# A group's one-hot made by two compares of two blocks in place of one compare of four

## The chip, the core and the metric

The kernel runs on one core of a Trainium2 chip. The metric is the device time of one execution in microseconds (us). The engines are named as the profile names them: PE is TensorE (matmul), PEld its weight load, DVE is VectorE, ACT is ScalarE, POOL is GpSimd, SP is SyncE.

## The reference

A graph of 12500 nodes with 256 features and 200000 edges, sorted by destination, goes through two SAGE convolutions, a linear layer, a residual sum and a layer norm:

```
def _sage_conv(x, src, dst, W_l, b_l, W_r):
    msgs = x[src]
    agg = jax.ops.segment_sum(msgs, dst, num_segments=N_NODES)
    deg = jax.ops.segment_sum(jnp.ones((src.shape[0],), x.dtype), dst, num_segments=N_NODES)
    mean = agg / jnp.maximum(deg, 1.0)[:, None]
    return mean @ W_l + b_l + x @ W_r
...
h = jax.nn.relu(_sage_conv(x, src, dst, W1_l, b1, W1_r))
h = jax.nn.relu(_sage_conv(h, src, dst, W2_l, b2, W2_r))
return h @ W3 + b3
...
x = _layernorm(x + _L0_gnn_ref(...), axis=-1)
```

## The kernel before, in words

The edges are cut into blocks of 128, and four blocks (GB) make a group. The first 348 blocks belong to five crowded windows of 125 nodes and are summed in a dense way, by counting edges into a matrix; the other 304 groups (NGG) of each of the two layers go the sparse way, and the change is there.

For each block of a sparse group POOL issues one indirect DMA (L445), which reads a column of source indices (`scol`, in SBUF) and fetches 128 rows of x, in the second layer of `z_dram`, into `ring`. The ring holds four groups (R), so POOL waits at the first and at the fourth block of a group until PE has used what lay there (`s_gr`). In all POOL issues 1216 such DMAs in a layer, in an order that is written out by the loops.

For each group DVE makes a one-hot of 128 edges by 125 nodes for each of the four blocks, in `mark_group`: it compares the int16 destinations `dcol` (each broadcast over 125 places) with an int16 `iota` (broadcast over the four blocks), and writes float32 into `oh`. This instruction, at L1014, is called the mark here. PE then multiplies the four one-hots with the four blocks of rows (`product`, L537) and waits ahead of the first for the mark (`s_oh`). DVE adds the product to the sums of the right window (`add_masked`, L971, two instructions). Its queue is in program order: mark of a group, then the sum of the group two before, then what else belongs to the stage.

In most of layer 0 DVE also prepares the dense counting: after every second group it copies counts out (L1105) and makes one-hots of edge blocks (`mark_blocks`) with one compare at L1064 (a TENSOR_TENSOR of two int16 inputs in SBUF, 128x256) and two at L1067 (TENSOR_SCALAR, 128x500) for each pair of blocks. PE multiplies these (L588), and the counts go to DRAM and come back as operands of the dense steps (L614). When a window of nodes is complete, `dense1` or `dense2` runs its small products.

Of the kernel before, what the change touches and what calls it, by code (L numbers as in the profile page):

```python
# [149 lines left out]
ALU = mybir.AluOpType  # L150
# [8 lines left out]
def build(nc, x, src, dst, W1l, b1, W1r, W2l, b2, W2r, W3, b3, c_f, c_s, c_win, c_node, x_turned, out):  # L159
# [5 lines left out]
    with ExitStack() as ctx:  # L165
# [6 lines left out]
        def sem(name):  # L172
            return ctx.enter_context(nc.semaphore(name))
# [105 lines left out]
        s_oh = [sem(f"s_oh{l}") for l in range(2)]  # L279
# [513 lines left out]
        def _(v):  # L793
# [82 lines left out]
            cols = dcol[:, G0 * GB - C0:NG * GB - C0].rearrange("p (g b) -> p g b", b=GB)  # L876
# [120 lines left out]
            def columns(i, nb):  # L997

                g = (ga, gb)[i % 2]
                blk = v.snap(g, min_val=0, max_val=(NGG - 2) * 4) + (G0 * GB - C0 + (4 if i in (1, 2) else 0))  # L1000
                return dcol[:, bass.ds(blk, nb)].unsqueeze(2).to_broadcast([P, nb, WN])

            def marks(i, nb):
                return ohf[:, i * OH:i * OH + nb * WN].rearrange("p (b n) -> p b n", n=WN)

            def places(off, nb):
                return iota[:, bass.ds(v.snap(off, min_val=1, max_val=WN) + (CJ + FN), WN)].unsqueeze(1).to_broadcast(
                    [P, nb, WN])

            def mark_group(l, i, nb, off):  # L1010
                cv = v.snap(c, min_val=1, max_val=NGG + 1)
                to, cols, at = marks(i, nb), columns(i, nb), places(off, nb)
                v.wait_ge(s_mm[l], cv)
                v.tensor_tensor(to, cols, at, ALU.is_equal).then_inc(s_oh[l], 1)  # L1014

            def later_pass(l, i, nb, k, w, off):
                v.reg_add(extra, extra, 1)
# [21 lines left out]
            def group(l, i, nb, builds=False):  # L1039
                w, off, passes, _ = row_of(i)  # L1040
                with v.If(v.snap(unit) < v.snap(passes)):
                    with v.Fori(1, v.snap(passes, min_val=1, max_val=NW)) as k:
                        later_pass(l, i, nb, k, w, off)
                mark_group(l, i, nb, off)
                if i == 0:
                    four_rows(back, gb)
                if i == 3:
                    v.reg_add(ga, ga, 8)
                    four_rows(front, ga)
                if builds:  # L1050
                    chunk_row()
                add_product(l, i, *(behind[i] if i < 2 else row_of(i - 2)[0:2]))
                if i >= 2:
                    for to, word in zip(behind[i - 2], row_of(i)[0:2]):
                        v.reg_mov(to, word)
                if i == 3:
                    v.reg_add(gb, gb, -8)
                    turn_banks()
# [392 lines left out]
```

## Time and profile before

| | before |
|---|---|
| median of 3 runs | 3229.39 us (3220.55 to 3232.63) |
| the profiled execution's own time | 3230.69 us |
| its span, first to last instruction | 3228.9 us |
| POOL busy | 2375.1 us (74% of the span), 2439 instructions |
| PE busy | 2512.9 us (78%) |
| DVE busy | 1485.1 us (46%), 3552 instructions |
| ACT busy | 477.1 us (15%) |

Busy time is the sum of the durations of an engine's instructions; register, branch, semaphore and DMA-issuing instructions are not counted, except that POOL's indirect DMAs are, since POOL itself prepares them. What is idle can be a wait or the short set-up between two instructions, which the profile calls "issue".

### The profile page before, as it was taken

How to read it: one execution, taken by the hardware profiler on the slowest of the kernel's cores; microseconds unless marked ns; L12 is line 12 of the kernel's file. 1: busy time of each engine (PE TensorE's matmuls, PEld its weight loads, DVE VectorE, ACT ScalarE, POOL GpSimd, SP SyncE). 2: the span in 40 equal slices, each digit the busy share in tenths (PEclk: the TensorE clock that was granted, in tenths of full speed). 3: DMA queues.
4: the chain of work that ended last, by engine and by line, in shares of the span. 5: the costliest groups of instructions: out<-in, count | busy, mean ns of one | idle time of the engine just before them, and what ended most of it. 6: DMA issues, size and time to landing. Idle time of an engine off the chain costs nothing.

```text
span 3228.9 us, 55769 instructions
## 1 busy us (share of the span) xinstructions
PE 2512.9 (78%) x11463; PEld 2051.5 (64%) x11464; DVE 1485.1 (46%) x3552; ACT 477.1 (15%) x1511; POOL 2375.1 (74%) x2439
## 2 busy tenths in 40 slices
PE   4787788888888888687756677878877878878866
PEld 3545576677677677576644556767766757757755
DVE  6777656665655655433333333333333333333332
ACT  2001000100101100010101121112112212212113
POOL 4757777777777777777747777777777777777775
PEclk8989999999999999899978889988889989989888
DMA  4435687777687687777745667657757757757743
GB/s 125 131 111 163 203 253 234 207 242 250 192 250 247 196 255 250 242 221 218 226 150 179 188 188 221 212 169 225 217 177 228 223 168 228 223 167 223 229 127 109
DMA packets 497280, 651.35 MB, mean 202 GB/s; under 512 B 185323, under 2 KB 415630, under 8 KB 493964
## 3 DMA queue, kind: packets, MB, share of 16 engines
q0 software_dynamic: 116736, 318.92, 32.6%
q1 hardware_dynamic: 298224, 254.51, 25.4%
q10 hardware_dynamic: 82204, 76.83, 7.8%
q14 instruction: 98, 0.80, 0.1%
q8 instruction: 18, 0.29, 0.0%
HBM read 579.62 MB, written 70.41 MB: 201 GB/s over the span
## 4 chain that ended last, share of the span: by engine, by line
POOL 35%; PE 23%; issue 19%; DVEq 8%; DMA 8%; DVE 5%; ACT 1%; PEld 0%; SPq 0%; PEldq 0%; ACTq 0%; POOLq 0%
POOL ring L445 35%; PE ps L537 13%; DMA ring<-z_rows,scol 4%; PE ps L614 4%; DMA ring<-in_x,scol 2%; PE psY L663 2%; DVEq L991 2%; DVE acc L971 1%; PE psB L588 1%; DVE oh L1067 1%; PE psY L647 1%; DVE oh L1014 1%; PE psY L692 1%; PE psT L707 1%; DVEq L971 1%
## 5 line engine op out<-in xcount | busy, mean ns | idle before, releaser
L537 PE MATMUL ps<-ring,oh 128*125 128x257 f32 (+1 forms) x4864 | 1335.4, 424 | 564.1 <-DMA ring<-z_rows,scol 251.2
L445 POOL DMA_INDIRECT ring<-in_x,scol x1216 | 1192.1, 980 | 426.2 <-issue 356.8
L537 PEld LDWEIGHTS ps<-ring,oh 128*125 128x125 f32 x4864 | 973.1, 208 | 823.7 <-issue 670.2
L445 POOL DMA_INDIRECT ring<-z_rows,scol x1216 | 1182.4, 972 | 400.9 <-issue 355.6
L971 DVE SCALAR_TENSOR_TENSOR acc<-ps,cf,acc x1224 | 536.1, 480 | 678.6 <-PE ps L537 463.8
L1014 DVE TENSOR_TENSOR oh<-dcol,iota 128x500 f32 x608 | 414.4, 682 | 303.2 <-issue 210.2
L614 PE MATMUL ps<-scratch 128*125 128x257 f32 (+1 forms) x2000 | 498.8, 398 | 11.8 <-DMA scratch<-counts 8.3
L614 PEld LDWEIGHTS ps<-scratch 128*125 128x125 f32 x2000 | 471.0, 297 | 40.6 <-DMA scratch<-counts 8.7
L1370 ACT ACTIVATE work<-psT,b2c 128x125 f32<-128x125 f32 x200 | 62.0, 362 | 1193.3 <-PE psT L711 1193.3
L588 PE MATMUL psB<-oh 128*128 (+1 forms) x546 | 166.0, 402 | 77.7 <-DVE oh L1067 70.8
L1329 ACT COPY work<-psY 125x256 f32<-125x256 f32 x100 | 37.2, 372 | 1264.3 <-PE psY L647 1264.3
L1121 DVE TENSOR_TENSOR acc<-ps,acc 125x256 f32 (+2 forms) x100 | 42.6, 426 | 358.1 <-PE ps L614 345.6
L663 PEld LDWEIGHTS psY<-work,w 128*128 128x128 f32 x1600 | 202.2, 198 | 7.7 <-issue 1.2
L1067 DVE TENSOR_SCALAR oh<-iota,cf,key 128x500 int16 (+1 forms) x546 | 202.2, 412 | 0.0
L663 PE MATMUL psY<-work,w 128*128 128x125 f32 (+1 forms) x1600 | 201.2, 281 | 0.9 <-issue 0.9
L588 PEld LDWEIGHTS psB<-oh 128*128 (+1 forms) x546 | 50.7, 98 | 174.4 <-issue 147.5
L647 PE MATMUL psY<-w,hT 128*125 128x256 f32 x400 | 114.5, 412 | 16.8 <-issue 14.6
L707 PE MATMUL psT<-hT,w 128*128 x800 | 121.6, 274 | 0.0
L1064 DVE TENSOR_TENSOR oh<-iota,key 128x256 int16 (+1 forms) x273 | 114.3, 419 | 10.9 <-PE psB L588 8.8
L707 PEld LDWEIGHTS psT<-hT,w 128*128 128x128 f32 x800 | 113.3, 192 | 6.0
L692 PE MATMUL psY<-w,work 128*125 128x256 f32 x400 | 112.2, 406 | 5.0 <-ACT work L1370 2.5
L1181 DVE RECIPROCAL rs<-sd 125x1 f32 (+1 forms) x100 | 16.4, 164 | 204.0 <-ACT sd L1395 178.0
(139 smaller groups left out, 1149.1 us busy)
## 6 DMA issues: line engine op xcount, KB each, us to landing
scratch<-counts SPq DMA_DIRECT2D x200, 312.5 KB
scratch<-in_x SPq DMA_DIRECT2D x114, 512.0 KB, 4.6
scratch<-z_rows SPq DMA_DIRECT2D x114, 512.0 KB, 4.0
counts<-scratch SPq DMA_DIRECT2D x25, 1250.0 KB
ring<-in_x,scol POOLq DMA_INDIRECT x1216
ring<-z_rows,scol POOLq DMA_INDIRECT x1216, 3.7
scratch<-in_x SPq DMA_DIRECT2D x114, 128.0 KB, 6.5
scratch<-z_rows SPq DMA_DIRECT2D x114, 128.0 KB, 4.6
```

The costliest lines, as they stand in the source:

```text
L445: pool.indirect_dma_start(ring[:, slot, b, 0:D], None, rows_dram, bass.IndirectOffsetOnAxis(scol[:, n - C0:n - C0 + 1], 0)).then_inc(rows[ ...
L537: mm = pe.matmul(psA[0:WN, bass.ds(bank, W)], oh[:, slot, b, :], ring[:, slot, b, 0:W], start=(b == 0), stop=(b == nb - 1))
L588: mm = pe.matmul(psB[:, 0:n], oh1[:, bass.ds(at, P)], oh1[:, bass.ds(at + P, n)], start=first and b == 0, stop=True, skip_group_check=True)
L614: mm = pe.matmul(psD[0:WN, 0:W], lin_a[:, q, :, :, k].rearrange("p f n -> p (f n)"), lin_x[:, q, k, 0:W], start=(q == 0 and k == 0), stop= ...
L647: mm = pe.matmul(psZ[0:WN, 0:D], hT[:, k * WN:(k + 1) * WN], w2[:, k, 0:D], start=(k == 0), stop=(k == 1))
L663: mm = pe.matmul(psH[:, m * WN:(m + 1) * WN], w1[:, a, k, m * P:(m + 1) * P], of, start=(a == 0 and k == 0), stop=(a == 1 and k == 1))
L692: pe.matmul(at, tT[:, k, :], w3[:, k, :], start=(k == 0), stop=False)
L707: pe.matmul(psT[:, m * WN:(m + 1) * WN], w2[:, k, D + m * P:D + (m + 1) * P], hT[:, bass.ds(q + k * WN, WN)], start=(k == 0), stop=False)
L971: ins = v.scalar_tensor_tensor(out=to, in0=psA[0:WN, bass.ds(bank, W)], scalar=mask[0:WN, bass.ds(k, 1)], in1=to, op0=ALU.mult, op1=ALU.add)
L1014: v.tensor_tensor(to, cols, at, ALU.is_equal).then_inc(s_oh[l], 1)
L1064: v.tensor_tensor(s[:, :, 0:P], iota[:, 0:P].unsqueeze(1).to_broadcast([P, 2, P]), key[:, 0, bass.ds(at, 2)].unsqueeze(2).to_broadcast([P, ...
L1067: ins = v.tensor_scalar(s[:, b, P:P + n], iota[:, table:table + n], base, key[:, 1, bass.ds(at + b, 1)], ALU.add, ALU.is_equal)
```

## The change

`mark_group` issues two compares where it issued one. The first covers blocks 0 and 1, the second blocks 2 and 3, with the same inputs and the same output tile. The semaphore `s_oh` that PE waits for is raised by the second.

```
             def mark_group(l, i, nb, off):
                 cv = v.snap(c, min_val=1, max_val=NGG + 1)
                 to, cols, at = marks(i, nb), columns(i, nb), places(off, nb)
+                h = nb // 2
                 v.wait_ge(s_mm[l], cv)
-                v.tensor_tensor(to, cols, at, ALU.is_equal).then_inc(s_oh[l], 1)
+                v.tensor_tensor(to[:, 0:h], cols[:, 0:h], at[:, 0:h], ALU.is_equal)
+                v.tensor_tensor(to[:, h:nb], cols[:, h:nb], at[:, h:nb], ALU.is_equal).then_inc(s_oh[l], 1)
```

DVE's program around the second mark of layer 0 stands like this before (ISA rows are instructions on DVE's sequencer that set registers; L977 and L971 are the sum of an earlier group):

```order
L1011 ISA
L1014 ISA
L1014 TENSOR_TENSOR oh<-dcol,iota 128x500
L977 ISA
L971 ISA x2
L971 SCALAR_TENSOR_TENSOR acc<-ps,cf,acc 125x257
```

And like this in the changed kernel, at the same place:

```order
L1011 ISA
L1015 ISA
L1015 TENSOR_TENSOR oh<-dcol,iota 128x250
L1016 ISA
L1016 TENSOR_TENSOR oh<-dcol,iota 128x250
L977 ISA
L971 ISA x2
L971 SCALAR_TENSOR_TENSOR acc<-ps,cf,acc 125x257
```

One sequencer instruction and one compare are added, the two compares are neighbours in the queue, and nothing else changes its place. It is so at every mark; on the other engines no instruction is added or moved.

## Rows read from the trace of the kernel before

**Rows 1.** Groups by line, POOL: count, busy us, mean ns, idle before and its releasers.

```profile
L445 POOL DMA_INDIRECT ring<-in_x,scol x1216 | 1192.1, 980 | 426.2 <-issue 356.8 <-PE ps L537 63.3 <-ACT scol L1307 6.1
L445 POOL DMA_INDIRECT ring<-z_rows,scol x1216 | 1182.4, 972 | 400.9 <-issue 355.6 <-DMA z_rows<-work 30.7 <-PE ps L537 14.6
```

**Rows 2.** Line L445 by itself, layer 1: duration in ns, min/median/max.

```profile
L445 POOL DMA_INDIRECT ring<-z_rows,scol x1216: 942/946/1454, 1650.1 to 3201.8; - x174
```

**Rows 3.** POOL's waits from 30 to 240 us: total us, times, longest.

```profile
POOL ring L445 <- PE ps L537: 46.0, 8, 19.1
```

**Rows 4.** POOL's waits from 240 to 1600 us, same columns.

```profile
POOL ring L445 <- PE ps L537: 17.2, 36, 6.5
```

**Rows 5.** Timeline, two marks and the POOL issues beside them: start, us, instruction.

```profile
376.17 0.68 DVE L1014 TENSOR_TENSOR oh<-dcol,iota 128x500 f32 x1 [1.38 <-issue]
376.22 1.45 POOL L445 DMA_INDIRECT ring<-in_x,scol  x1 [0.30 <-issue]
...
3052.62 0.75 DVE L1014 TENSOR_TENSOR oh<-dcol,iota 128x500 f32 x1 [0.51 <-issue]
3052.67 0.95 POOL L445 DMA_INDIRECT ring<-z_rows,scol  x1 [0.30 <-issue]
```

**Rows 6.** Line L1014 by stretch: from:to, length, DVE busy us (count), then clock and DMA.

```profile
30.00:240.00 210.00, 24.46 (x36) 0.85 0.35 107
240.00:1645.00 1405.00, 182.47 (x268) 0.94 0.73 224
1645.00:3203.00 1558.00, 207.43 (x304) 0.89 0.64 197
```

**Rows 7.** Groups by line, DVE, columns as in the first group.

```profile
L971 DVE SCALAR_TENSOR_TENSOR acc<-ps,cf,acc x1224 | 536.1, 480 | 678.6 <-PE ps L537 463.8 <-issue 214.5
L1014 DVE TENSOR_TENSOR oh<-dcol,iota 128x500 f32 x608 | 414.4, 682 | 303.2 <-issue 210.2 <-PE ps L537 91.2
L1067 DVE TENSOR_SCALAR oh<-iota,cf,key 128x500 int16 (+1 forms) x546 | 202.2, 412 | 0.0
L1064 DVE TENSOR_TENSOR oh<-iota,key 128x256 int16 (+1 forms) x273 | 114.3, 419 | 10.9 <-PE psB L588 8.8 <-issue 1.4
```

**Rows 8.** Timeline, DVE alone, between 157 and 160 us.

```profile
157.55 0.68 DVE L1014 TENSOR_TENSOR oh<-dcol,iota 128x500 f32 x1 [1.01 <-issue]
158.15 0.87 DVE L971 SCALAR_TENSOR_TENSOR acc<-ps,cf,acc  x2
158.95 0.68 DVE L1014 TENSOR_TENSOR oh<-dcol,iota 128x500 f32 x1
```

**Rows 9.** Timeline, POOL issues beside counting compares that follow on each other.

```profile
747.59 0.41 DVE L1064 TENSOR_TENSOR oh<-iota,key 128x256 bf16<-128x256 int16 x1
747.65 1.18 POOL L445 DMA_INDIRECT ring<-in_x,scol  x1 [0.30 <-issue]
747.93 0.72 DVE L1067 TENSOR_SCALAR oh<-iota,cf,key 128x500 bf16<-128x500 int16 x2
...
152.28 0.72 DVE L1067 TENSOR_SCALAR oh<-iota,cf,key 128x500 bf16<-128x500 int16 x2
152.47 1.03 POOL L445 DMA_INDIRECT ring<-in_x,scol  x1 [0.30 <-issue]
```

**Rows 10.** Timeline, POOL issues where L1064 follows directly on L1067 (first, last).

```profile
254.03 0.73 DVE L1067 TENSOR_SCALAR oh<-iota,cf,key 128x500 bf16<-128x500 int16 x2
254.50 1.42 POOL L445 DMA_INDIRECT ring<-in_x,scol  x1 [0.30 <-issue]
254.67 0.42 DVE L1064 TENSOR_TENSOR oh<-iota,key 128x256 int16 x1
...
1205.12 0.72 DVE L1067 TENSOR_SCALAR oh<-iota,cf,key 128x500 bf16<-128x500 int16 x2
1205.65 1.34 POOL L445 DMA_INDIRECT ring<-in_x,scol  x1 [0.30 <-issue]
1205.76 0.42 DVE L1064 TENSOR_TENSOR oh<-iota,key 128x256 int16 x1
```

## The prediction

> **What bounds the kernel now.** I read the groups by line first. Busy shares name no winner (PE 78%, POOL 74%, DVE 46%), so I asked what ends the idle time of each engine. For POOL the answer is short [rows 1]: its 2432 issues take 1192.1 + 1182.4 us, and of the 827 us of idle time between them 712.4 us are "issue", the fixed pause of 0.30 us ahead of each one. What is left is real waiting: 77.9 us on PE, 30.7 us at the change of layer, 6.1 us at the start. Even the 77.9 us are mostly the same 0.30 us pauses under another name: from 240 to 1600 us there are 36 of them in 17.2 us, and one alone is 6.5 us [rows 4]. So after 240 us POOL goes from one issue to the next without a stop, and PE and DVE have room beside it. The time is: start, then 1216 issues, the change of layer, 1216 issues, tail. Before 240 us it is otherwise: POOL waits 46.0 us for free ring slots, of which one wait of 19.1 us is the set-up [rows 3]; the other 27 us mean that PE and DVE, with the counting on top, are slower there than POOL.
>
> Next I asked whether a POOL issue always takes the same. It does not: the median is 946 ns and the longest 1454 [rows 2], and the sums exceed 1216 x 0.946 = 1150.3 us by 41.8 us in layer 0 and by 32.1 us in layer 1 [rows 1]. Every one of these microseconds is on the path. The timeline shows where they come from [rows 5]. At 376.17 us a mark starts on DVE, 0.05 us ahead of a POOL issue, and the issue takes 1.45 us. The mark ends at 376.85, 0.63 us after the issue began, and the extra is 0.50 us: the issue is held until the mark ends, less 0.125 us. At 3052.62 the mark is as early within the rounding, and the other side wins: POOL takes its usual 0.95 and the mark takes 0.75. So whichever of the two is first keeps the other out, and a mark holds for its whole duration.
>
> From this the cost of a mark can be worked out. POOL issues start every 0.97 + 0.30 = 1.27 us. If a mark of 0.68 us falls at a chance place, it delays an issue that starts between 0.05 and 0.555 us after it, by 0.505 us falling to 0. The mean is 0.505² / 2 / 1.27 = 0.100 us for a mark. Layer 1, where no counting compares run, has 32.1 us on 304 marks [rows 1, 6], or 0.106: the marks explain nearly all of it.
>
> **The change part by part.** Removed: 608 compares of 500 elements at 682 ns. Added: 1216 of 250, and one register set-up for each group. The nearest row for a half is L1064, the same kind of instruction with 256 elements: 419 ns [rows 7]; I take 0.42.
>
> *DVE's own time.* Two neighbours overlap: the pair at L971 takes 0.87 us though each takes 0.48 [rows 7, 8], so the second starts 0.085 us before the first ends. Two halves then take 0.42 + 0.42 - 0.085 = 0.755, 0.075 us more than the mark. Without any overlap it would be 0.16 more. Where DVE only waits it is 0. After 240 us POOL's pace covers it: a later mark delays PE's product, and the ring hides that, since POOL hardly ever waits for a slot there [rows 4]. Without that cover it would be 608 x 0.075 = 46 us. Before 240 us there is no cover: in rows 8 a mark starts as the pair before it ends, so DVE has no gap to give. 36 marks lie there [rows 6]: 36 x 0.075 = 2.7 us, between 0 and 5.8. I take 3 us, all paid as longer waits of POOL. The next instruction behind a mark is the sum of an earlier group, and PE waits for that too, so the 3 us are the same ones.
>
> The Trainium skill speaks against the change here ("VectorE: DVE Perf Modes", the section on the TRN2 errata): SBUF sources cost a fixed latency per instruction, and a float32 tensor_tensor takes (N + 151) / 0.96 ns. By that, as an estimate, a half takes 418 ns, as the trace's 419 for 256 elements bears out. Two of them in full would make the 36 marks 5.5 us dearer; the overlapped pair in rows 8 makes it 2.7.
>
> *POOL's delays, 268 + 304 = 572 marks after 240 us.* A half of 0.42 us alone delays an issue that starts 0.05 to 0.295 us after it, by at most 0.245: in row 747.59 the L1064 compare ends 0.35 after the issue began and costs it 0.23, and the compare right behind it does not add [rows 9]. What matters is whether POOL gets in between the two halves. The trace shows three kinds of neighbours. After a TENSOR_TENSOR a TENSOR_SCALAR lets POOL in (747.65). Between two TENSOR_SCALAR too: the first ends 0.21 us into the issue at 152.47 and costs 0.085 [rows 9]. But where a TENSOR_TENSOR follows directly on a held issue, POOL stays out until that one ends as well: 1.42 us at 254.50, with the second compare ending at 255.09, and 1.34 at 1205.65 [rows 10]. I counted eight such meetings where the wait for the first compare alone was at or over 0.05 us; in seven, of which these are the first and last, POOL waited for both, and below 0.05 us it got in. The two halves are a TENSOR_TENSOR behind a TENSOR_TENSOR. What decides seems to be the second instruction, so I take the row that it is nearest to, rows 10.
>
> Then, with the second half starting 0.335 after the first: an issue that would wait 0.05 to 0.245 for the first half waits 0.335 longer. The areas are 0.245²/2 = 0.030 for each half, plus 0.195 x 0.335 = 0.065: 0.125 / 1.27 = 0.099 us a group, against 0.100 now. The gain of the shorter hold is given back by the second one: 572 x -0.001 = -1 us.
>
> *Sum.* 3230.7 - 1 + 3 = 3233 us against the profiled execution's 3230.69; this was 1.3 above the median of the runs, so 3232 for the median.
>
> **The rivals.**
> *A, POOL gets in between the halves.* For it: rows 9, and that in rows 10 the first compare is of another kind. Against it: rows 10 are the only ones in which a TENSOR_TENSOR follows. A group costs 2 x 0.030 / 1.27 = 0.047, and 572 x -0.053 = -30 us: 3204, as a median 3202. The Trainium skill would have it so ("SBUF — State Buffer", the section on who interferes with whom): a DVE instruction with two SBUF inputs and a GpSimd one that reads SBUF lock each other out for one instruction, the first to issue winning. Rows 5 agree on the hold, rows 10 do not on its end.
>
> *C, POOL stays out over both halves, gap and short waits included (slower).* One hold of 0.755: an issue 0.05 to 0.63 us after the start waits up to 0.58, 0.58²/2/1.27 = 0.132 us a group. 572 x 0.032 = 18 us, with the 3 us 3252, as a median 3250. It decides if the issues that start between 0.25 and 0.39 us after a mark wait too. Against it: those below 0.05 us of wait got in.
>
> *D, DVE's added work makes POOL wait after 240 us (slower).* It takes the ring's slack away: if the stretch without cover reached to all of layer 0's 304 marks, 304 x 0.075 = 23 us: 3252 as a median. Against it: rows 4.
>
> **How the numbers follow.** Forecast 0.57, A 0.28, C 0.10, D 0.05. The meetings are a matter of phase, and every change shifts it: one delay scatters by about 0.17 us, 572 of them by 0.17 x 24 = 4 us, so the forecast's own range is 3224 to 3241. The whole range takes in A with its scatter and leaves out C and D: 3197 to 3246. About 0.5%, 16 us, is what a measurement of this kernel tells from no change. A is faster by more in nearly all its scatter, the forecast is within, C and D are slower: 0.27, 0.60, 0.13.
>
> **What would show it.** Halves of about 0.42 us with starts 0.335 apart; POOL's longest issues still near 1.4 to 1.5 us, and its sum in layer 1 within some 5 us of 1182.4. If A holds, layer 1's sum falls to about 1165 and hardly any issue passes 1.20 us; if C, the sum rises to about 1192. POOL's waits for PE before 240 us should be some 3 us longer, and after 240 us unchanged; D would show new ones. The prediction is wrong if a TENSOR_TENSOR behind another does not take the hold again.

## The result: faster by 0.7%, and POOL does get in between the halves

| | before | after |
|---|---|---|
| median of 10 runs each | 3228.35 us (3220.55 to 3239.07) | 3205.36 us (3198.15 to 3212.0) |
| ratio, 95% interval | | 0.9932 [0.9917, 0.9946] |
| profiled execution, its span | 3230.69, 3228.9 us | 3211.59, 3209.8 us |

The time moved where no change was forecast. It is near what rival A would give (3202 us), not the forecast (3232 us, own range 3224 to 3241). It lies in the whole range of 3197 to 3246 only because that took in A.

The groups by line, POOL and DVE, of the changed kernel (count, busy us, mean ns, idle before and its releasers) answer to [rows 1] and [rows 7]:

```profile
L445 POOL DMA_INDIRECT ring<-in_x,scol x1216 | 1178.2, 969 | 432.0 <-issue 350.4 <-PE ps L537 75.4 <-ACT scol L1309 6.1
L445 POOL DMA_INDIRECT ring<-z_rows,scol x1216 | 1163.7, 957 | 407.5 <-issue 359.5 <-DMA z_rows<-work 31.4 <-PE ps L537 16.6
...
L1015 DVE TENSOR_TENSOR oh<-dcol,iota 128x250 f32 x608 | 257.7, 424 | 333.0 <-issue 266.5 <-PE ps L537 62.6
L1016 DVE TENSOR_TENSOR oh<-dcol,iota 128x250 f32 x608 | 252.5, 415 | 0.0
```

The issues became 13.9 us shorter in layer 0 and 18.7 us in layer 1, 32.6 us together; POOL's idle time ahead of them grew by 5.8 and 6.6 us, 12.4 together; after the last issue 1.1 us were added. That is -19.1 us, the difference of the two spans. The halves last 424 and 415 ns.

Line L445 by itself in layer 1 of the changed kernel (min/median/max in ns), against [rows 2]: the longest issue fell from 1454 to 1197 ns, the median stayed.

```profile
L445 POOL DMA_INDIRECT ring<-z_rows,scol x1216: 940/946/1197, 1642.8 to 3181.6; - x174
```

The timeline of the changed kernel (start, us, instruction) shows how, where a first half is ahead of an issue:

```profile
2236.87 0.42 DVE L1015 TENSOR_TENSOR oh<-dcol,iota 128x250 f32 x1 [1.08 <-PE ps L537]
2236.94 1.17 POOL L445 DMA_INDIRECT ring<-z_rows,scol  x1 [0.30 <-issue]
2237.20 0.41 DVE L1016 TENSOR_TENSOR oh<-dcol,iota 128x250 f32 x1
...
2346.77 0.42 DVE L1015 TENSOR_TENSOR oh<-dcol,iota 128x250 f32 x1 [12.91 <-issue]
2347.11 0.41 DVE L1016 TENSOR_TENSOR oh<-dcol,iota 128x250 f32 x1
...
2350.86 0.94 POOL L445 DMA_INDIRECT ring<-z_rows,scol  x1 [2.35 <-PE ps L537]
```

At 2236.94 the issue starts 0.07 us after the first half, which ends at 2237.29. Less 0.125 us that is a wait of 0.225, and 0.946 + 0.225 = 1.17, the row's own time: POOL waits for the first half and for nothing of the second, which ends at 2237.61 and would have made it 1.49. I call it a meeting where an issue starts while one compare runs, the next compare starts before that one ends, and the wait for the first, reckoned as above, is at least 0.05 us. Where POOL was first and the issue took its usual time, it isn't counted. In every other meeting the issue fits, within 0.03 us, either the wait for the first compare alone (POOL was let in) or the wait for both (POOL was held over both). In the changed kernel the halves have 90 meetings, and in all 90 POOL was let in after the first half. The second part of the fence belongs to a wait that the change also brought; it comes up below.

POOL's waits in the changed kernel from 30 to 240 us (total us, times, longest) are 2.5 us more than in [rows 3]:

```profile
POOL ring L445 <- PE ps L537: 48.5, 9, 19.1
```

Its waits from 240 to 1600 us, against [rows 4]:

```profile
POOL ring L445 <- PE ps L537: 21.4, 55, 2.2
```

Here 19 more of the pauses of 0.30 us (5.7 us) stand under this name, so real waiting did not grow in this stretch.

### The profile page after: what moved, and what is told of

Read it like the earlier page. It is cut to its first block, busy times and chain, and to the rows that moved or that the text cites. A ratio compares the mean times of both kernels' runs of the same rounds, so it can differ in the third digit from the quotient of the medians.

```text
span 3209.8 us, 56985 instructions
## 1 busy us (share of the span) xinstructions
PE 2502.1 (78%) x11463; PEld 2048.3 (64%) x11464; DVE 1535.8 (48%) x4160; ACT 477.1 (15%) x1511; POOL 2342.6 (73%) x2439
## 3 DMA queue, kind: packets, MB, share of 16 engines
q0 software_dynamic: 116736, 318.92, 32.6%
## 4 chain that ended last, share of the span: by engine, by line
POOL 34%; PE 23%; issue 21%; DMA 8%; DVEq 8%; DVE 6%; ACT 1%; PEld 0%; SPq 0%; ACTq 0%; PEldq 0%; POOLq 0%
POOL ring L445 34%; PE ps L537 13%; PE ps L614 4%; DMA ring<-z_rows,scol 4%; DMA ring<-in_x,scol 3%; PE psY L663 2%; DVE acc L971 1%; PE psB L588 1%; DVE oh L1069 1%; PE psY L647 1%; DVEq L991 1%; DVEq L1162 1%; DVEq L1034 1%; DVEq L982 1%; DVEq L971 1%
## 5 line engine op out<-in xcount | busy, mean ns | idle before, releaser
L445 POOL DMA_INDIRECT ring<-in_x,scol x1216 | 1178.2, 969 | 432.0 <-issue 350.4
L445 POOL DMA_INDIRECT ring<-z_rows,scol x1216 | 1163.7, 957 | 407.5 <-issue 359.5
L971 DVE SCALAR_TENSOR_TENSOR acc<-ps,cf,acc x1224 | 535.9, 480 | 644.3 <-PE ps L537 393.0
L1015 DVE TENSOR_TENSOR oh<-dcol,iota 128x250 f32 x608 | 257.7, 424 | 333.0 <-issue 266.5
L1016 DVE TENSOR_TENSOR oh<-dcol,iota 128x250 f32 x608 | 252.5, 415 | 0.0
```

What stands on the lines that cost most here:

```text
L445: pool.indirect_dma_start(ring[:, slot, b, 0:D], None, rows_dram, bass.IndirectOffsetOnAxis(scol[:, n - C0:n - C0 + 1], 0)).then_inc(rows[ ...
L971: ins = v.scalar_tensor_tensor(out=to, in0=psA[0:WN, bass.ds(bank, W)], scalar=mask[0:WN, bass.ds(k, 1)], in1=to, op0=ALU.mult, op1=ALU.add)
L1015: v.tensor_tensor(to[:, 0:h], cols[:, 0:h], at[:, 0:h], ALU.is_equal)
L1016: v.tensor_tensor(to[:, h:nb], cols[:, h:nb], at[:, h:nb], ALU.is_equal).then_inc(s_oh[l], 1)
```

## The experiments

The theory after the result: an instruction of DVE with two inputs in SBUF keeps POOL's issue out while it runs, POOL gets in between the two halves, and so each half holds for itself. The rival: the gain has nothing to do with the hold's length, but comes from what else the edit does to DVE's program (one more set-up, code in another place, marks that meet issues at another phase). And if the theory holds, what made rows 10 different?

### Is it the length of the hold?

**e1_four** makes four compares of one block.

```
-                v.tensor_tensor(to, cols, at, ALU.is_equal).then_inc(s_oh[l], 1)
+                for q in range(nb):
+                    ins = v.tensor_tensor(to[:, q:q + 1], cols[:, q:q + 1], at[:, q:q + 1], ALU.is_equal)
+                ins.then_inc(s_oh[l], 1)
```

> Four compares of one block each, in place of two of two blocks. Theory (each compare holds POOL out by itself, for its own length, and POOL gets in between neighbours): a compare of 125 elements takes about 0.29 us and can delay an issue by 0.29 - 0.175 = 0.115 us at most, on average 4 x 0.115^2 / 2 / 1.27 = 0.02 us a group. POOL's issues in layer 1 fall from 1163.7 us to about 1157, and after the first few hardly one is over 1.07 us. On DVE a group costs 0.15 us more, so the stretch before 240 us is some 4 to 5 us longer. If only these two count, the time is some 10 us below the changed kernel, about 3195. If the larger code stalls DVE at the ends of loops, as it seems to after the change, that is given back and the time stays at 3200 to 3212. Rival (the gain came from another phase between DVE and POOL, not from shorter holds): POOL's layer 1 sum stays within 5 us of 1163.7 or goes back towards 1182.

Measured 3247.24 us, ratio 1.0045 [1.0028, 1.0061]. Groups by line, POOL, of this kernel:

```profile
L445 POOL DMA_INDIRECT ring<-in_x,scol x1216 | 1170.5, 963 | 480.1 <-issue 351.2 <-PE ps L537 122.7 <-ACT scol L1309 6.1
L445 POOL DMA_INDIRECT ring<-z_rows,scol x1216 | 1159.4, 953 | 410.7 <-issue 354.9 <-DMA z_rows<-work 31.8 <-PE ps L537 24.0
```

The holds shrink further, as the theory has it (longest issue of layer 1 1082 ns), but in layer 0 POOL is idle 480.1 us in place of 426.2: it waits for PE, which waits for DVE. Four compares of 0.29 us are too much for DVE there. This is rival D's mechanism, at twice the number of compares. The time was missed; the holds were not.

**e2_pad** is the kernel before with two semaphore increments behind each mark, DVE's work without a shorter hold.

```
+                v.sem_inc(s_pad, 1)
+                v.sem_inc(s_pad, 1)
```

> The kernel before, one compare of four blocks, with two semaphore increments that nobody waits for behind each mark, so that DVE's program is longer by as many instructions as after the change. Theory (the change made DVE's loop of layer 1 too large to be kept, and DVE fetches code where the loop goes back): POOL's issues in layer 1 stay near 1182 us, DVE shows idle stretches of 5 to 12 us at the four ends of the window loop in layer 1, and POOL waits there for PE for 1 to 3 us: 3228 to 3238 us. Rival (the stalls belong to the compares themselves): no such stretches, 3228 us.

Measured 3249.89 us, 1.0059 [1.0039, 1.008], above the expected 3228 to 3238. The issues of layer 1 take 1182.5 us as in [rows 1], layer 0's 1195.9, and POOL's idle time is 9.7 and 5.2 us longer. So more instructions on DVE bring no gain, rather a loss.

**e3_psum_l1** keeps one compare of four blocks and lets it read the places, in layer 1 alone, from a copy in PSUM.

```
-            def places(off, nb):
+            def places(off, nb, l=0):
+                if l == 1:
+                    return psB[:, bass.ds(v.snap(off, min_val=1, max_val=WN), WN)].unsqueeze(1).to_broadcast([P, nb, WN])
...
+            link(v.tensor_copy(psB[:, 0:2 * WN], iota[:, CJ + FN:CJ + FN + 2 * WN]))
```

> The kernel before, one compare of four blocks, but in layer 1 the places 0 to 124 are read from a copy in PSUM (in the bank of the counts, which these inputs do not need in layer 1; the spare path for further crowded windows is given up there). Theory (a mark keeps POOL out because both of its inputs are in SBUF): the marks of layer 1 still take about 0.68 us but delay no issue; POOL's issues in layer 1 fall from 1182.4 to about 1151 us and none is over 1.05 us; the time falls by 25 to 31 us, to 3197 to 3204, if the ring has room for it. Layer 0 stays at 1192. Rival (the hold comes with the output or with the length of any DVE instruction): layer 1 stays at 1182 and the time at 3228.

Measured 3200.29 us, 0.9902 [0.9886, 0.9919]. Groups by line, POOL and DVE, layer 1 of this kernel:

```profile
L445 POOL DMA_INDIRECT ring<-z_rows,scol x1216 | 1153.3, 948 | 400.3 <-issue 359.5 <-DMA z_rows<-work 29.8 <-PE ps L537 11.0
...
L1016 DVE TENSOR_TENSOR oh<-dcol,psB 128x500 f32 x304 | 205.3, 675 | 117.5 <-issue 75.6 <-PE ps L537 41.6
```

The mark is as long as before (675 ns) and holds no one: the mean issue of layer 1 is 948 ns where the median is 949, so no excess is left. It is the second SBUF input that holds, and nearly all of layer 1's 32 us of excess were the marks'. The Trainium skill ("SBUF — State Buffer", section "Who interferes with whom") says that a DVE instruction with at most one SBUF input, outside its two-port modes, does not contend with GpSimd, and that one with two contends with a GpSimd instruction that reads SBUF. The trace agrees: the mean issue took 972 ns with two and takes 948 with one.

**e11_two_l1** makes halves in layer 1 only.

```
+                if l == 1:
+                    h = nb // 2
+                    v.tensor_tensor(to[:, 0:h], cols[:, 0:h], at[:, 0:h], ALU.is_equal)
+                    v.tensor_tensor(to[:, h:nb], cols[:, h:nb], at[:, h:nb], ALU.is_equal).then_inc(s_oh[l], 1)
```

> Two compares in layer 1 only, one in layer 0. POOL's issues: 1192 us in layer 0, 1164 in layer 1, so that the time falls by 16 to 18 us, to 3211 to 3215, if nothing is given back there. Theory (DVE fetches code at the ends of layer 1's window loop because of where the loop lies in the program): layer 0 has not grown, the loop starts where it did, and the stretches of 5 us are not there. Rival (because of the loop's length): they are there, POOL waits for PE for 1 to 3 us at them, and the time is 3215 to 3222.

Measured 3213.37 us against 3232.77, 0.9934 [0.9918, 0.9951], inside the expected 3211 to 3215. Groups by line, POOL, of this kernel:

```profile
L445 POOL DMA_INDIRECT ring<-in_x,scol x1216 | 1195.4, 983 | 421.2 <-issue 355.2 <-PE ps L537 60.0 <-ACT scol L1312 5.9
L445 POOL DMA_INDIRECT ring<-z_rows,scol x1216 | 1164.5, 958 | 400.4 <-issue 354.3 <-DMA z_rows<-work 30.0 <-PE ps L537 16.2
```

Within the intervals, half of the change gives the whole gain. Layer 1's sum falls as in the full change, and its idle time stays at 400.4 us as before, where the full change has 407.5. The 13.9 us that the full change saves in layer 0 meet 12.4 us of new idle time in the two layers.

### Where the rest of the gain went

After 240 us POOL has seven waits of over 1 us in the changed kernel: in layer 0 2.17, 1.43, 1.87 and, at its end, 5.51 us; and in layer 1 1.27 (2107 us), 2.35 (2351) and 3.20 (2596). Before there was one, of 6.55 us, in layer 0, and none in layer 1. The timeline above shows the one at 2350.86: DVE had stood still for 12.91 us ahead of the mark at 2346.77, put down to "issue", so no semaphore. It happens at each of the four returns of layer 1's loop over windows (2091, 2334, 2583, 2824 us), for 8.7 to 12.9 us, and the ring hides all but the three waits. DVE's waits ahead of marks from 1700 to 3150 us (total, times, longest) in the kernel before:

```profile
DVE oh L1014 <- issue: 63.9, 99, 1.4
```

The same waits in the changed kernel, 48 us more and the longest 12.9 us:

```profile
DVE oh L1015 <- issue: 112.0, 112, 12.9
```

The same in e11, which has none of it:

```profile
DVE oh L1016 <- issue: 69.0, 103, 1.3
```

The table of DMA queues has a second sign (packets, MB, share), the queue that the profile calls instruction, in the kernel before:

```profile
q14 instruction: 98, 0.80, 0.1%
```

And in the changed kernel:

```profile
q14 instruction: 119, 0.97, 0.1%
```

It has 98 packets in e11 too. Here, where DVE stands still, some 20 packets more come through this queue.

**e12_shift** is the kernel before with 56 increments, never run, in a branch ahead of layer 1. It moves the loop and changes nothing in it.

```
+            with v.If(1 < v.snap(unit)):
+                for _ in range(56):
+                    v.sem_inc(s_pad, 1)
```

> The kernel before, with 56 DVE instructions that are never executed ahead of layer 1, so that layer 1's code lies as far back as if layer 0 had two compares. Theory (place): DVE stands idle for 5 us and more at the four ends of the window loop in layer 1, POOL's issues take the same 1182 us, and the time is 0 to 5 us above the kernel before. Rival (length): no such stretches and the same time.

Measured 3240.05 us against 3232.77, 1.0013 [1.0, 1.0027], which is hardly told from no change. DVE's waits ahead of marks, as above, in e12:

```profile
DVE oh L1014 <- issue: 103.8, 106, 11.5
```

The stalls are there (2107, 2352, 2602, 2847 us), with 118 packets in the queue and waits of POOL of 2.41, 1.26 and 3.21 us, though the loop is as long as before, while e11's longer loop has none. So the place of the loop in the program decides, not its length alone: a side effect of code added ahead of it. e2's stalls lie at the same ends of the loop.

### What made rows 10 different?

Rows 10 were read as: a TENSOR_TENSOR behind a held issue takes the hold again. The halves show it doesn't. In rows 10 the first compare is a TENSOR_SCALAR, so I put one there.

**e4_ts_first** puts a TENSOR_SCALAR with immediates in place of the first half; **e5_ts_ptr** gives it two per-partition operands from SBUF; **e6_ts_ptr_key** gives e5's second compare the form of L1064 at 500 elements. The edit shown is e5's, against the changed kernel.

```
-                v.tensor_tensor(to[:, 0:h], cols[:, 0:h], at[:, 0:h], ALU.is_equal)
+                v.tensor_scalar(ohf[:, i * OH:i * OH + h * WN].bitcast(BF16), iota[:, 0:CJ], bs[:, 0:1], wt[:, 1:2],
+                                ALU.add, ALU.is_equal)
```

> The changed kernel with the first half replaced by a compare of the other kind, TENSOR_SCALAR over 500 int16 elements into bf16 as at L1067 before, written over blocks 0 and 1 of the one-hot; the one-hot of these two blocks is left out. Theory (rows 10 were a matter of the first instruction: only behind a TENSOR_SCALAR of that kind does a TENSOR_TENSOR keep POOL out again): layer 1 shows some 20 issues of 1.35 to 1.45 us, held until the second half ends, and its longest is no longer 1.20; POOL's sum there is about 1165 to 1170. Rival (what keeps POOL out in rows 10 belongs to the counting stage, its semaphores or its place in the program): in layer 1 no issue is over 1.20 us.

> As the run with a TENSOR_SCALAR for the first half, but with two per-partition operands read from SBUF, as at L1067 before; the one-hot of blocks 0 and 1 is left out again. Theory (a TENSOR_SCALAR with operands from SBUF, about 0.41 us, is what lets the compare behind it keep POOL out, as in rows 10): layer 1 shows some 15 to 25 issues of 1.30 to 1.43 us. Rival (it is the form of the second compare, or something else of the counting stage): the longest issue of layer 1 stays at 1.20 us.

> The same first instruction, and as the second a compare in the form of L1064 before: an int16 iota broadcast over two blocks against two float32 columns, written as bf16, here with 500 elements and about 0.68 us; the whole one-hot is left out. If the form of the second compare decides, layer 1 shows issues up to 1.7 us, held until the second compare ends though they began under the first. If the first instruction decides, both this run and the one before show held issues. If neither shows any, with the longest issue here at 1.45 us (the second compare alone), rows 10 are a matter of the counting stage and stay open.

Measured 3203.52 us, 0.9916 [0.9899, 0.9932] for e4. The others ran once each, e5 at 3212.76 us beside 3232.92 and e6 at 3249.51; in e6 the second compare lasts 670 ns, and layer 1's sum is 1195.8 us. With one TENSOR_SCALAR ahead POOL got in after it in 25 of 25 meetings in e4 (the longest issue of layer 1 is 1195 ns), in 39 of 40 in e5 and in 30 of 30 in e6. So one TENSOR_SCALAR ahead is not what made rows 10 different.

**e9_two_inc** and **e10_ts_ptr_inc** add a semaphore increment to the first instruction, as the counting compares have one: e9 to the changed kernel (its edit is shown), e10 to e5.

```
-                v.tensor_tensor(to[:, 0:h], cols[:, 0:h], at[:, 0:h], ALU.is_equal)
+                v.tensor_tensor(to[:, 0:h], cols[:, 0:h], at[:, 0:h], ALU.is_equal).then_inc(s_pad, 1)
```

> The changed kernel, with a semaphore increment on the first half too, which nobody waits for. In rows 10 the compare that came first raised a semaphore; in the change and in the runs so far the first of the two halves does not. Theory (a TENSOR_TENSOR keeps POOL out behind a compare that raises a semaphore): issues of 1.3 us and more appear in layer 1, some 40 to 50 of them with 0.335 us extra, and POOL's sum there goes back from 1164 to about 1180. Rival (the increment plays no part): the longest issue of layer 1 stays at 1.20 us and the sum at 1164 to 1168.

> The fifth run, a TENSOR_SCALAR with operands from SBUF ahead of the second half, and now with an increment on it, so that the first instruction is in all respects that of rows 10; the one-hot of blocks 0 and 1 is left out. Theory (kind and increment of the first instruction together decide): layer 1 shows issues of 1.30 to 1.43 us. Rival (it is the counting stage): longest 1.23 us as in the fifth run.

Measured 3212.88 us for e9 and 3199.21 for e10, one run each. POOL got in after the first half in 76 of 76 meetings in e9 and after one TENSOR_SCALAR in 33 of 34 in e10. The increment plays no part.

**e13_pair_l1** puts the counting stage's own pair into layer 1, **e14_key_const** takes the register offset out of the counting stage, **e15_tt_last** moves L1064 behind the two L1067 of its own pair of blocks. The edits of e13 and e14 are shown in part.

```
+                    v.tensor_scalar(ohf[:, i * OH:i * OH + h * WN].bitcast(BF16), iota[:, 0:CJ], bs[:, 0:1],
+                                    key[:, 1, bass.ds(kk + 1, 1)], ALU.add, ALU.is_equal).then_inc(s_pad, 1)
+                    v.tensor_tensor(m[:, :, 0:P], iota[:, 0:P].unsqueeze(1).to_broadcast([P, 2, P]),
+                                    key[:, 0, bass.ds(kk, 2)].unsqueeze(2).to_broadcast([P, 2, P]),
+                                    ALU.is_equal).then_inc(s_oh[l], 1)
...
-                                key[:, 0, bass.ds(at, 2)].unsqueeze(2).to_broadcast([P, 2, P]), ALU.is_equal)
+                                key[:, 0, 0:2].unsqueeze(2).to_broadcast([P, 2, P]), ALU.is_equal)
```

> In layer 1 the pair of halves is replaced by the counting stage's own pair, a TENSOR_SCALAR of 500 elements and behind it the TENSOR_TENSOR of 128x256 with its key columns at a register's offset (layer 1's one-hots are left out, so its sums are not those of the reference). Theory F, the pair's form with its register offset makes POOL stay out over both: some issues of layer 1 that would wait for the TENSOR_SCALAR alone take up to about 1.45 us, and its sum is near 1180 us. Theory S, something of the counting stage does it (what else its engines do there): no issue of layer 1 passes about 1.25 us and the sum is 1163 to 1170 us. In the counting stage itself, unchanged, 3 to 12 issues are held over both in either theory.

> The kernel before, with the counting stage's TENSOR_TENSOR reading fixed key columns in place of a register's offset (the counts are then not those of the reference). If the register offset is what makes POOL stay out over both compares, no issue in 240 to 1600 us waits for a TENSOR_TENSOR behind a TENSOR_SCALAR that held it first, and the meetings look like those of the halves. If it isn't, 5 to 12 such issues remain. The time is that of the kernel before, 3225 to 3242 us, in either case.

> The kernel before, with the counting stage's TENSOR_TENSOR behind the two TENSOR_SCALAR of its own pair of blocks instead of ahead of them. A TENSOR_TENSOR then always follows a TENSOR_SCALAR without a wait in between. If the pair itself makes POOL stay out, issues that met the second TENSOR_SCALAR wait for the TENSOR_TENSOR as well in 10 cases or more, up to 1.45 us, and layer 0's sum rises by 2 to 6 us over 1192 us. If what is met is a coincidence of the sequence before (the copy of the counts, or the wait for PE that stood ahead of the TENSOR_TENSOR), few or none are held over both.

Measured 3206.95, 3232.36 and 3233.34 us, one run each, beside 3229.25 for the kernel before. In e13 POOL got in after the TENSOR_SCALAR in 21 of 21 meetings, so theory F fell. In e14 it was held over both in 8 of 10, so the register offset isn't it. In e15 it was held over both in 8 of 19, fewer than the 10 expected if the pair itself did it, and layer 0's sum did not rise (1192.4). What e13 lacked was the second TENSOR_SCALAR that stands ahead in the counting stage.

**e16_triple_l1** puts a second TENSOR_SCALAR ahead of e13's pair; **e17_tt_mid** puts L1064 between the two L1067 in the kernel before.

```
+                    v.tensor_scalar(oh1[:, i * CJ:(i + 1) * CJ], iota[:, 0:CJ], bs[:, 0:1],
+                                    key[:, 1, bass.ds(kk, 1)], ALU.add, ALU.is_equal).then_inc(s_pad, 1)
```

> As e13, with a second TENSOR_SCALAR of 500 elements ahead of the pair in layer 1, so that the three instructions stand there as they follow on each other in the counting stage (layer 1's one-hots are left out). If two TENSOR_SCALAR in a row are what lets the TENSOR_TENSOR keep POOL out, about half of the issues in layer 1 that wait at least 0.05 us for the second TENSOR_SCALAR wait for the TENSOR_TENSOR as well, up to 1.45 us. If it takes something else of the counting stage, none does. The time is not of interest: DVE has 0.33 us more in each group of layer 1 and POOL one more hold.

> The kernel before, with the counting stage's TENSOR_TENSOR between the two TENSOR_SCALAR of its pair of blocks. If two TENSOR_SCALAR in a row are needed, no issue is held over a TENSOR_SCALAR and the TENSOR_TENSOR behind it. If they are not, about half of those that wait 0.05 us or more for the first TENSOR_SCALAR are held over both, as with the other two orders. The time is that of the kernel before, 3225 to 3242 us.

Measured 3206.6 and 3236.06 us, one run each, beside 3229.25. Line L445 by itself, layer 1, of e13 (min/median/max in ns):

```profile
L445 POOL DMA_INDIRECT ring<-z_rows,scol x1216: 942/946/1231, 1639.3 to 3177.9; - x174
```

And of e16:

```profile
L445 POOL DMA_INDIRECT ring<-z_rows,scol x1216: 942/946/1454, 1643.4 to 3177.6; - x174
```

One more TENSOR_SCALAR brings the long issues back in layer 1, where no counting runs. The timeline of e16 has one of them, at 1.45 us:

```profile
2139.11 0.41 DVE L1021 TENSOR_SCALAR oh<-iota,cf,key 128x500 bf16<-128x500 int16 x1
2139.42 0.41 DVE L1023 TENSOR_SCALAR oh<-iota,cf,key 128x500 bf16<-128x500 int16 x1
2139.53 1.45 POOL L445 DMA_INDIRECT ring<-z_rows,scol  x1 [0.30 <-issue]
2139.74 0.42 DVE L1025 TENSOR_TENSOR oh<-iota,key 128x256 bf16<-128x256 int16 x1
```

Of 20 meetings of this kind in layer 1 of e16 POOL was held over both in 13. In e17 both kinds stand side by side, as its timeline shows:

```profile
592.47 0.40 DVE L1068 TENSOR_SCALAR oh<-iota,cf,key 128x500 bf16<-128x500 int16 x1
592.62 1.06 POOL L445 DMA_INDIRECT ring<-in_x,scol  x1 [0.31 <-issue]
592.79 0.42 DVE L1066 TENSOR_TENSOR oh<-iota,key 128x256 bf16<-128x256 int16 x1
...
631.21 0.73 DVE L1068 TENSOR_SCALAR oh<-iota,cf,key 128x500 bf16<-128x500 int16 x2
631.71 1.37 POOL L445 DMA_INDIRECT ring<-in_x,scol  x1 [0.30 <-issue]
631.85 0.42 DVE L1066 TENSOR_TENSOR oh<-iota,key 128x256 int16 x1
```

Behind one TENSOR_SCALAR (592.62) the issue takes 1.06 us, 0.946 and the wait for that one; behind two (631.71) it takes 1.37, the wait for the TENSOR_TENSOR as well. In e17 POOL was let in in 9 of 9 meetings behind one, and held over both in 8 of 10 behind two. That two remain there at all was overlooked in its expectation: the last L1067 of one pair of blocks stands directly ahead of the first of the next. If two were not needed, about half of the meetings behind one should have been held, and none was. Over the 19 profiles of this study, meetings as above:

| directly ahead of the TENSOR_TENSOR | held over both | let in after the first |
|---|---|---|
| one TENSOR_TENSOR | 0 | 416 |
| one TENSOR_SCALAR | 2 | 157 |
| two TENSOR_SCALAR in direct succession | 137 | 29 |
| three TENSOR_SCALAR in direct succession | 0 | 5 |

"The first" is the instruction that the issue met, the last one ahead of the TENSOR_TENSOR. Three in succession stand in e5, e6 and e10, where the group's own TENSOR_SCALAR follows directly on the two of the counting stage. Why two of them pass the hold on, why not always, and why not with that third one behind them, stays open.

### A better version

**e7_two_l0_psum_l1** joins the change in layer 0 with e3's PSUM input in layer 1; **e8_psum_l1_two** makes halves in both.

```
+                if l == 0:
+                    h = nb // 2
+                    v.tensor_tensor(to[:, 0:h], cols[:, 0:h], at[:, 0:h], ALU.is_equal)
+                    v.tensor_tensor(to[:, h:nb], cols[:, h:nb], at[:, h:nb], ALU.is_equal).then_inc(s_oh[l], 1)
+                else:
+                    v.tensor_tensor(to, cols, at, ALU.is_equal).then_inc(s_oh[l], 1)
```

> Two compares of two blocks in layer 0, as in the change; in layer 1 one compare of four with the places in PSUM, as in the third run, so that DVE's loop there is as small as before (the spare path for further crowded windows is given up in layer 1). Theory: layer 0 gives the 14 us of shorter holds less some 6 us of longer waits, layer 1 gives 30: 3186 to 3194. POOL's issues: about 1178 us in layer 0, 1153 in layer 1; no wait of POOL for PE over 0.5 us in layer 1. Rival (both gains draw on the same slack, and PE is the bound once POOL is faster): no better than the third run, 3197 to 3203.

> The changed kernel, two compares in both layers, with the places of layer 1 in PSUM. No compare of layer 1 holds POOL out, so its only difference from the run before it is that layer 1 has two compares instead of one. Theory (in layer 1 the second compare costs code that DVE has to fetch at the ends of the window loop): POOL's issues in layer 1 are the same 1153 us, DVE shows stretches of 5 to 12 us at the four ends, and POOL waits there for PE: 4 to 10 us above the run before. Rival (the extra code is hidden by the ring): the same time within 2 us.

Measured 3196.41 us, 0.9888 [0.9867, 0.9909], above the expected 3186 to 3194, and 3201.18 us, 0.99 [0.988, 0.9919], both against 3232.92. Groups by line, POOL, of e7:

```profile
L445 POOL DMA_INDIRECT ring<-in_x,scol x1216 | 1178.8, 969 | 429.2 <-issue 356.8 <-PE ps L537 66.5 <-ACT scol L1315 6.0
L445 POOL DMA_INDIRECT ring<-z_rows,scol x1216 | 1149.9, 946 | 405.4 <-issue 357.0 <-DMA z_rows<-work 31.2 <-PE ps L537 17.1
```

Layer 1 is at 1216 x 0.946 us, its floor, and e7 beats the changed kernel: the intervals of their ratios do not overlap. Its interval does overlap that of e3 (0.9902 [0.9886, 0.9919]), so what the halves of layer 0 add to e3 is not shown. DVE stands still at the ends of layer 1's loop in e7 too, and POOL waits there for 2.93 and 1.71 us, where no wait over 0.5 was expected: the loop is as long as before, but it lies elsewhere. Whether halves in layer 1 still cost anything (e8) is not settled by these runs.

## Why the prediction was wrong, point by point

- *What bounds the kernel*: held. What an issue of POOL gains is in the time, less what POOL waits elsewhere.
- *DVE's own time*: held. The halves take 424 and 415 ns (0.42 forecast), their starts lie 0.34 us apart (2346.77 and 2347.11; 0.335 forecast), and POOL's waits before 240 us are 2.5 us longer (3 forecast). The 2.5 are the difference of two profiles: in others with layer 0 as before these waits sum to 42.1 (e3), 43.9 (e12) and 44.9 us (e11), and with halves there to 46.5 (e7), 49.0 (e8, e9) and 50.7 (e13).
- *POOL's delays*: here it failed, at the step "What decides seems to be the second instruction, so I take the row that it is nearest to, rows 10". It forecast 0.099 us a group and -1 us; in layer 1 it is (1163.7 - 1150.3) / 304 = 0.044, and the issues became 32.6 us shorter. Whether POOL stays out is not decided by the second instruction: behind a TENSOR_TENSOR it was let in 416 of 416 times. The seven meetings of rows 10 all had two TENSOR_SCALAR ahead, which is what e13, e16 and e17 show to be needed (behind one POOL was held over both in 2 of 159 meetings). They were too few, and all of one stage, to tell which of their traits did it.
- *Rival A* had the right mechanism and nearly the right sizes: 0.047 us a group (0.044), layer 1's sum near 1165 us (1163.7), hardly an issue past 1.20 us (longest 1.197). It did not foresee POOL's waits after 240 us. Its 3202 us are only 3 below the median, and that is partly luck: for the profiled execution its sum gives 3204 us, and 3211.59 was measured, since the issues gained 32.6 us (30 forecast) but 13.5 us came back as idle time and tail (3 forecast).
- *Waits after 240 us unchanged*: missed. In layer 1 there are three new ones, 1.27 + 2.35 + 3.20 = 6.8 us, from DVE's stalls at the returns of a loop whose code had moved; and in layer 0 there are new ones of 2.17, 1.43 and, at its end, 5.51 us, while the one of 6.55 shrank to 1.87. No run took the cause of those in layer 0 apart.
- *Rivals C and D* did not come about. D's mechanism is real, at four compares (e1).
- *The rule named beside rival A*, one hold for each instruction (the Trainium skill, "SBUF — State Buffer", section "Who interferes with whom"), agrees with the 416 meetings behind a TENSOR_TENSOR. It disagrees with the 137 behind two TENSOR_SCALAR: there a second instruction held as well.

## What to carry to other kernels

Where DVE and POOL meet, first ask whether the DVE instruction can take one input from PSUM: in layer 1 that took the whole delay away, while splitting took 18.7 of 32.1 us and made DVE's part longer. When rows show a rare case, list everything that stands around it, also ahead of it, before carrying it to another place. And when code is added to an engine's loop, look for idle time called "issue" at the ends of the loop.

## What the runs showed of the hardware that was not expected

- A loop of DVE stands still at each return or not at all, by where it lies in the program. The kernel before and e11 have no such stall in layer 1, while the changed kernel has four of 8.7 to 12.9 us and e12 four of 8.7 to 11.5. The instruction queue has 98 packets in the first two and 119 and 118 in the others.
- The undisturbed issue of POOL has two levels: its median in layer 1 is 946 ns in some profiled executions (before, after, e7, e13, e16) and 949 in others (e1 to e4, e8, e11, e12). e5 and e10, which differ by one semaphore increment, have 949 and 946. The undisturbed issues differ by 2.7 ns in the mean, and over 2432 that is 6.6 us, a reason to compare sums only with the median beside them. Each kernel has one profile, so whether a kernel changes its level from one execution to the next is not shown.
